# Level 0's attention, cross attention and routing, and level 1's cross attention and routing, as pipelines over eight chains

## What was changed

Two stretches of the program are replaced by a new stage kind, `flow`: one for level 0 (attention, norm, cross attention, norm, routing), one for level 1 (cross attention, norm, routing). A flow has eight visits, one for each chain of each group, and goes in ticks; each tick has one sequence in its scores, the one before in its transposes and the one before that in its value products. Every other step of a chain has a fixed slot (two slots in a tick) counted from the tick in which its visit starts, so the steps after one chain's attention are issued during the next chains' sequences. The eight banks of PSUM are divided anew: two for scores, two for transposes or keyed scores, one each for the value products and for sums or spreads, two for everything else. Filler is issued only in ticks that have no sequence at any stage. The routing of the last group, parts of which ran inside the expert stage before, is finished in the flow, and it takes its gates by the same formula as other groups. The flow code also holds steps for level 2 and 3, which `FLOWS = (0, 1,)` leaves unused.

The program's order, the slots and the banks:

```diff
     out = []
     for part in range(len(MIXTURES) + 1):
+        if part in (1,):
+            for g in range(GROUPS):
+                out += sequence(f"mixed {part - 1}", g)
         if part == 1:
-            for g in range(GROUPS):
-                out += sequence("mixed", g)
             out.append(dict(kind="layers", name="L1_layers"))
-        for g in range(GROUPS):
+        if part in FLOWS:
+            out.append(dict(kind="flow", name=f"flow{part}", flow=part))
+        for g in range(GROUPS) if part not in FLOWS else ():
             out += sequence(part, g)
         if part < len(MIXTURES):
             out.append(MIXTURES[part])
     return out
...
+LANES = 2 * CHAINS
+FLOWS = (0, 1,)
+PART_OF = {"L0_attn": 0, "L1_xattn": 1, "L2_attn": 2, "L2_a1": 2, "L2_a2": 2, "L3_attn": 2, "L3_ffn": 2}
...
+def routing_steps(route, at, pairs):
+
+    count = at + 1 + pairs
+    return [(at, "logits", route)] + [(at + 1 + i, "choose", route) for i in range(pairs)] + \
+        [(count, "count", route), (count + 1, "rows", route), (count + 1, "gate", route)] + \
+        [(count + i, "number", route) for i in range(4)] + [(count + 4, "divide", route)]
+
+
+def crossed_steps(name, at):
+
+    return [(at - 3, "x_keys", name), (at - 1, "x_queries", name), (at, "x_scores", name), (at + 1, "x_norm", name),
+            (at + 2, "x_turn", name), (at + 3, "x_out", name), (at + 4, "squares", name + "_ln"),
+            (at + 5, "variance", name + "_ln")]
+
+
+HEAD = [(-6, "keys", None), (-5, "queries", None), (-4, "values", None), (12, "out", None)]
...
+STEPS = {
+    "L0_attn": HEAD + [(13, "centre", "L0_attn_ln"), (14, "variance", "L0_attn_ln")] + crossed_steps("L0_xattn", 16)
+    + routing_steps("L0_route", 22, 6),
+    "L1_xattn": HEAD + [(13, "squares", "L1_xattn_ln"), (14, "variance", "L1_xattn_ln")] + routing_steps("L1_route", 15, 6),
...
+def flow_visits(flow):
+
+    if flow < 2:
+        return [(("L0_attn", "L1_xattn")[flow], g, c) for g in range(GROUPS) for c in range(CHAINS)]
...
+class Flow:
+
+
+
+    def __init__(self, flow):
+        self.flow = flow
+        self.visits = [(stage_of(name, g, "mha"), c) for name, g, c in flow_visits(flow)]
+        last = max(slot for name, _, _ in flow_visits(flow)[-1:] for slot, _, _ in STEPS[name])
+        self.ticks = range(-3, PER * (len(self.visits) - 1) + last // 2 + 1)
+
+    def item(self, n):
+        if 0 <= n < PER * len(self.visits):
+            st, c = self.visits[n // PER]
+            return st, c, n % PER
+        return None
+
+    def due(self, slot):
+        out = []
+        for v, (st, c) in enumerate(self.visits):
+            for at, step, of in STEPS[untagged(st["name"])[0]]:
+                if 2 * PER * v + at == slot:
+                    out.append((step, of, st, c))
+        return out
...
         psum = [ctx.enter_context(nc.psum_tensor(f"bank{i}", [P, 512], F32)) for i in range(8)]
         banks = Banks(psum, {"flow": range(8), "scores": (0, 1, 2, 3), "turned": (4, 5), "attend": (6,), "wide": (7,),
                              "head": (4, 5), "first": (0, 1, 2), "second": (3, 4, 5),
+                             "front": (0, 1), "back": (2, 3), "sums": (4,), "rows": (5,), "work": (6, 7),
                              "item_scores": (0, 1), "item_turned": (2,), "item_out": (3,), "layer": (4, 5, 6, 7)})
```

TensorE's part (keys, queries, values, output, norms, cross attention and routing are functions called by `others`):

```diff
+                def flow(stage, second, then):
+                    drain(second)
+                    flow = Flow(stage["flow"])
+                    item = flow.item
...
+                    def scores_and_keys(t, rows):
+                        back = BACK_ROWS if rows == FRONT_ROWS else FRONT_ROWS
+                        now, prev = item(t), item(t - 1)
+                        if prev and not keyed(prev[0]):
+                            prev = None
+                        if now:
+                            st, c, s = now
+                            n, nk = st["name"], st["nk"]
+                            if s == 0 and rows == FRONT_ROWS:
+                                queries_arrived(st, c)
+                            for r in rows:
+                                b = bank(("scores", n, c, s, r), ("row_max" if keyed(st) else "probs", (n, c, s, r)), "front")
+                                if st["mask"]:
+                                    nc.tensor.matmul(b[:, 0:4 * nk], identb[:], mask[st["mask"]][:].unsqueeze(1)
+                                                     .to_broadcast([P, 4, P]), start=True, stop=False)
+                        if prev:
+                            st, c, s = prev
+                            for r in back:
+                                bank(("keyed", st["name"], c, s, r), ("probsT", (st["name"], c, s, r)), "back")
+                        for j in range(4):
...
+                        for j in range(4):
+                            if now:
+                                st, c, s = now
+                                n, nk = st["name"], st["nk"]
+                                for r in rows:
+                                    g32 = slice(32 * r, 32 * r + 32)
+                                    b = banks.where(("scores", n, c, s, r))
+                                    if st["D"] == 32:
+                                        ins = nc.tensor.matmul(b[:, j * nk:(j + 1) * nk], q4[c][g32, j, s * P:(s + 1) * P],
+                                                               k4[c][g32, j, s * nk:(s + 1) * nk], start=True, stop=True)
+                                        if j == 3:
+                                            ins.then_inc(*made("scores", (n, c, s, r)))
+                                    elif j == 0:
+                                        nc.tensor.matmul(b[:, 0:4 * nk], B["q"][c][g32, s * P:(s + 1) * P],
+                                                         km[c][g32, s, :, 0:nk], start=not st["mask"], stop=True
+                                                         ).then_inc(*made("scores", (n, c, s, r)))
...
+                    for t in flow.ticks:
+                        now, prev, past = item(t), item(t - 1), item(t - 2)
+                        scores_and_keys(t, FRONT_ROWS)
+                        if prev and keyed(prev[0]):
+                            turn_tops(*prev)
+                        if past and keyed(past[0]):
+                            totals(t - 2, *past)
+                        if past and not keyed(past[0]):
+                            turn_spread(t - 2, *past)
+                        if prev and keyed(prev[0]):
+                            shift(*prev, BACK_ROWS)
+                        if past:
+                            attend(t - 2, *past)
+                        if prev and not keyed(prev[0]):
+                            turn(t - 1, *prev, FRONT_ROWS)
+                        if not (now or prev or past):
+                            warm(6, "front")
+                        others(2 * t)
+                        scores_and_keys(t, BACK_ROWS)
+                        if prev and keyed(prev[0]):
+                            shift(*prev, FRONT_ROWS)
+                        if prev and not keyed(prev[0]):
+                            turn(t - 1, *prev, BACK_ROWS)
+                        if not (now or prev or past):
+                            warm(6, "back")
+                        others(2 * t + 1)
```

ScalarE's part:

```diff
+                def flow(stage, second, then):
+                    drain(second)
+                    flow = Flow(stage["flow"])
+                    item = flow.item
...
+                    def exps(t, st, c, s, rows):
+                        n, nk = st["name"], st["nk"]
+                        if rows == FRONT_ROWS:
+                            attended(t - 2)
+                        if st["rel"] and rows == BACK_ROWS:
+                            act.wait_ge(*have("near_shift", (n, c, s)))
+                            nc.scalar.activation(nearexp[t % 2][:], nearexp[t % 2][:], ACT.Exp
+                                                 ).then_inc(*made("near_exp", (n, c, s)))
+                        for r in rows:
+                            act.wait_ge(*have("row_max", (n, c, s, rows[-1] if st["rel"] else r)))
+                            for j in range(4):
+                                ins = nc.scalar.activation(probs[t % 2][:, r, j, 0:nk],
+                                                           banks.where(("scores", n, c, s, r))[:, j * nk:(j + 1) * nk], ACT.Exp,
+                                                           bias=rowmax[t % 2][:, 4 * r + j:4 * r + j + 1],
+                                                           accum_out=expsum[t % 2][:, 4 * r + j:4 * r + j + 1])
+                            ins.then_inc(*made("probs", (n, c, s, r)))
...
+                    for t in flow.ticks:
+                        now, prev, past = item(t), item(t - 1), item(t - 2)
+                        if past and not keyed(past[0]):
+                            take_spread(t - 2, *past)
```

(138 more changed lines are left out.)

793 lines of the change are left out of this document (762 added, 31 removed).

## The program it belongs to

```python
    # level 0: attention with 16 heads of 8 and rotary positions, causal
    Q = split_heads(x @ Wq); K = split_heads(x @ Wk); V = split_heads(x @ Wv)
    Q = _rope(Q); K = _rope(K)
    scores = jnp.einsum('bhqd,bhkd->bhqk', Q, K) / jnp.sqrt(jnp.float32(d_k))
    scores = jnp.where(causal[None, None], scores, -jnp.inf)
    attn = jax.nn.softmax(scores, axis=-1)
    out = jnp.einsum('bhqk,bhkd->bhqd', attn, V)
    return out.transpose(0, 2, 1, 3).reshape(B, S, D) @ Wo
    ...
    # level 0: cross attention with one head of 128 over 77 context tokens
    scores = jnp.einsum('bqe,bke->bqk', q, k)
    attn = jax.nn.softmax(scores, axis=-1)
    out = jnp.einsum('bqk,bke->bqe', attn, v)
    ...
    # level 1: cross attention with 16 heads of 8 over 77 context tokens
    attn = jnp.einsum('bqhd,bkhd->bhqk', Q, K) * SCALE
    attn = jax.nn.softmax(attn, axis=-1)
    O = jnp.einsum('bhqk,bkhd->bqhd', attn, V).reshape(B, xN, DIM)
    return O @ Wo.T
    ...
    # both mixtures: the two best of 8 experts for each token
    logits = xf @ Wr
    topk_p, topk_i = jax.lax.top_k(jax.nn.softmax(logits, axis=-1), TOP_K)
    ...
    x = _layernorm(x + _L0_attn_ref(x, ...))
    x = _layernorm(x + _L0_xattn_ref(x, ctx_512, ctx_512, ...))
    x = _layernorm(x + _L0_ffn_ref(x, ...))
    x = _layernorm(x + _L1_attn_ref(x, ...))
    x = _layernorm(x + _L1_xattn_ref(x, ctx_512, ...))
    x = _layernorm(x + _L1_ffn_ref(x, ...))
```

## The kernel as it stood

| what | value |
|---|---|
| time, median of 3 | 4634.23 us (4632.75 to 4649.03) |
| the profiled execution's own time | 4654.29 us |
| span of the profile | 4652.3 us |
| busy share of the span: TensorE, VectorE, ScalarE, GpSimd | 89%, 51%, 51%, 11% |
| mean granted TensorE clock | 0.949 of full speed |
| level 0's four groups, attention to routing | about 45 to 500 us of the span |
| level 1's cross attention and routing | about 1635 to 1995 us of the span |

### Profiler output for the unedited kernel

The page is one execution under the profiler, slowest core; times in us unless marked ns, Lnnn a source line. Parts: engine busy times, 40 slices in busy tenths (PEclk is TensorE's granted clock), DMA queues, the critical chain, the costliest instruction groups (busy, mean ns, idle before and its releaser), DMA issues.

```text
span 4652.3 us, 93259 instructions
## 1 busy us (share of the span) xinstructions
PE 4136.7 (89%) x35521; PEld 2445.4 (53%) x35521; DVE 2363.7 (51%) x6356; ACT 2364.6 (51%) x7477; POOL 534.5 (11%) x623
## 2 busy tenths in 40 slices
PE   7888997999999998888998888988899888998896
PEld 3444593555555466665544555445455454454592
DVE  5655325767666533354534555355553645446423
ACT  4656443666766643323544564454644546445342
POOL 0011250000000002152100002000110001100250
PEclk9999998999999997798999999999999999999897
DMA  5000271000000000063000000000000000000272
GB/s 223 18 13 13 76 225 51 8 8 8 8 8 8 1 5 18 16 185 96 15 15 10 1 10 23 14 10 6 10 26 15 1 6 15 6 2 1 76 228 72
DMA packets 109493, 179.94 MB, mean 39 GB/s; under 512 B 13536, under 2 KB 72160, under 8 KB 108928
## 3 DMA queue, kind: packets, MB, share of 16 engines
q1 hardware_dynamic: 94272, 143.84, 10.1%
q0 software_dynamic: 13632, 28.04, 1.7%
q10 hardware_dynamic: 1152, 2.10, 0.1%
HBM read 121.38 MB, written 52.54 MB: 37 GB/s over the span
## 4 chain that ended last, share of the span: by engine, by line
PE 62%; DVE 17%; ACT 12%; issue 4%; DMA 2%; SPq 1%; POOL 1%; DVEq 0%; POOLq 0%; ACTq 0%
PE bank L928 4%; PE bank L769 4%; PE bank L1367 3%; PE bank L802 3%; PE bank L1378 3%; PE bank L1082 3%; PE bank L1066 3%; PE bank L1539 2%; PE bank L945 2%; PE bank L776 2%; ACT probsT L1833 2%; ACT probsT L1700 2%; PE bank L790 2%; ACT work L1766 2%; PE bank L914 2%
## 5 line engine op out<-in xcount | busy, mean ns | idle before, releaser
L1766 ACT ACTIVATE work<-bank,rowmax 128x128 f32<-128x128 f32 x1536 | 538.2, 401 | 87.3 <-DVE rowmax L2341 87.3
L2221 DVE TENSOR_REDUCE rowmax<-bank 128x4 f32<-128x308 f32 (+1 forms) x512 | 277.4, 579 | 326.7 <-PE bank L1071 181.7
L1700 ACT ACTIVATE probsT<-bank 77x512 f32<-77x512 f32 (+1 forms) x512 | 276.9, 591 | 254.7 <-PE bank L1101 254.7
L769 PE MATMUL bank<-mask_causal,identb 128*128 128x512 bf16 x1387 | 372.8, 401 | 18.1 <-DVE qd L2183 8.7
L1766 ACT ACTIVATION_READ_ACCUMULATOR work<-bank,rowmax 128x1 f32 x1536 | 369.8, 241 | 0.0
L2341 DVE TENSOR_REDUCE rowmax<-bank 128x4 f32<-128x512 f32 x384 | 251.1, 686 | 197.8 <-PE bank L928 196.3
L945 PE MATMUL bank<-ident,work 128*128 128x128 f32 x1536 | 237.4, 286 | 89.5 <-DVE probsT L2407 86.2
L3053 POOL COPY spread<-small 128x2 f32<-128x2 f32 x48 | 9.2, 192 | 2246.2 <-ACT spreadT L1980 2207.5
L945 PEld LDWEIGHTS bank<-ident,work 128*128 128x128 f32 x1536 | 176.3, 144 | 169.3 <-DVE probsT L2407 130.5
L3074 POOL DMA_INDIRECT pair_rows<-qd,dest x234 | 224.3, 958 | 242.4 <-DVE qd L2916 194.2
L1833 ACT ACTIVATE probsT<-bank,rowmax 128x128 f32<-128x128 f32 x512 | 180.5, 363 | 120.9 <-DVE rowmax L2495 119.4
(11 more groups left out here) (403 smaller groups left out, 8630.7 us busy)
## 6 DMA issues: line engine op xcount, KB each, us to landing
slot<-in_w_L_ffn SPq DMA_DIRECT2D x78, 578.0 KB
expert_rows<-slot SPq DMA_DIRECT2D x36, 516.0 KB, 6.5
slot<-in_w_L_ffn SPq DMA_DIRECT2D x39, 450.0 KB
qd<-expert_rows SPq DMA_DIRECT2D x117, 129.0 KB
slot<-in_w_stream SPq DMA_DIRECT2D x25, 512.0 KB
back<-pair_rows SPq DMA_DIRECT2D x24, 512.0 KB, 4.3
pair_rows<-qd,dest POOLq DMA_INDIRECT x234
small<-in_w_small SPq DMA_DIRECT2D x1, 2354.5 KB, 8.7
```

The lines of the kernel that those rows point to most:

```text
L769: nc.tensor.matmul(b[:], identb[:], mask["causal"][:].unsqueeze(1).to_broadcast([P, 4, P]), start=True, stop=True)
L1700: nc.scalar.activation(probsT[t % 2][0:nk, r, :, :], banks.where(("keyed", n, c, s, r))[0:nk, :] .rearrange("p (j t) -> p j t", j=4), ACT. ...
L1766: ins = nc.scalar.activation(out, raw, ACT.Exp, bias=top, accum_out=expsum[t % 2][:, 4 * r + j:4 * r + j + 1])
L2221: V.tensor_reduce(rowmax[t % 2][:, 4 * r:4 * r + 4], banks.where(("scores", n, c, s, r))[:, 0:4 * nk] .rearrange("p (j k) -> p j k", j=4), ...
```

## Timing with the edit

Slower: a run takes 2.0% more time than it did.

The changed kernel takes 4727.77 us (median of 10 runs, 4706.91 to 4748.49) against 4633.51 us: a ratio of 1.020, 95% interval 1.0175 to 1.0226. It is 94 us slower; 99 us faster was forecast. The profiled span went from 4652.3 to 4735.0 us. The profiled execution of the kernel before was 21 us slower than its median, that of the changed kernel 9 us, so differences of some 10 us between single traces are not safe.

The account below looks back on a forecast made before the run. The prediction took level 0 to be bound by its serial loop between engines and level 1 by nearly full TensorE at the high clock. 4634 - 35 - 70 = 4529, stated as 4535 us, between 4440 and 4645.

Parts of the forecast that it names:

- a gain of 35 us: Level 0 as a pipeline: 374 us of ticks and 40 us of tail, 414 against 440 us, plus some deferred routing gone.
- a gain of 70 us: Level 1's cross attention as a pipeline: 240 us of ticks and 45 of lead and tail against some 355 us.
- Removing the inner crossings and hiding norms, cross attention and routing: Level 0: three inner crossings go, other steps hide under the next chain's sequences; about 50 us of each 110 us group.
- A tick of 11.7 us in level 0: Level 0: half tick's serial loop 5.3 us, nearer 5.9 with in-order waits of chores; 11.7 us a tick, 374 for 32.
- The tail of 40 us: Level 0: 40 us after the 32 ticks' 374 us, making 414 against 440 us.
- The saving that the prediction saw in the last group's routing: Level 0: part of the last group's deferred routing also gone, counted within the 35 us gain.
- A tick of 7.5 us in level 1: Level 1's cross attention: 7.5 us a tick at the high clock level, with chores and bank waits; 240 us of ticks.
- the strongest way to the other side: TensorE without filler stays at 1.2 GHz through level 1's pipeline, level 0 gains nothing: 4720 us; slower side given 0.12.

## Afterwards

### Why the prediction was wrong

**The main cause.** The pipeline removed level 0's crossings, the stretches of about 50 us between the attention of one group and that of the next, and gave the same time back, and more, in each tick. With two PSUM banks for the scores instead of four, TensorE cannot issue the next pair of scores before ScalarE has exponentiated the last one (51.7 us of TensorE's waits), and ScalarE's front half waits for value products that it does not need. A sequence takes 11.8 us in a quiet tick, the one of a chain's four with few chores, instead of 7.2, and 13.9 in the mean. With three score banks and that wait removed the quiet tick took 8.8 us, level 0 ended at 560.1 us as in the kernel before (561.0; 615.4 in the changed kernel), and the kernel was 48 of the 94 us faster. In level 1 the cause is the granted clock of TensorE: 0.62 over the pipeline against 0.79 before; eight filler matmuls a tick, which add 1.8 us of work, brought it to 0.95 and level 1 from 1478.5 to 1448.0 us. With level 1 left in its old order the kernel took 4691.94 us, so level 0 costs about 56 us and level 1 about 36.

Two terms of the forecast failed. For level 0 a gain of 35 us was forecast and the trace shows a loss of 54; 69 of these 89 us are the ticks. For level 1 a gain of 70 us was forecast and the trace shows a loss of 23 (the runs' times some 36); 92 of these 93 us are the ticks.

**Removing the inner crossings and hiding norms, cross attention and routing: right, and too little.** The 50 us gaps are gone: the exponentials run from 52 to 495 us without one. But the 32 sequences take 443.2 us where they took 410.8 with the gaps.

**A tick of 11.7 us in level 0: the first step that failed.** The serial loop through the engines was summed at 10.6 us, and its size was right: at the full clock the quietest ticks take 10.9, though the front half waits for value products (1.06 us) where the sum had a row maximum (0.69). For the chores that wait in order the sum allowed some 1.1 us a tick. Of four ticks of a chain one is quiet; the others, mostly 13 to 18 us, carry chores in the loop and in part the low clock, so the mean is 13.9 us and 32 ticks are 443 us instead of 374. The chain of waits through such a tick, 298.84 to 316.32 us, shows what stands in it:

```profile
307.39 0.59 ACT part L2694
...
308.00 0.63 ACT part L2698
308.63 0.49 ACT sq L2675
309.12 0.50 ACT x L2676
...
309.66 1.34 PE bank L932 x8
311.00 0.97 PE bank L1729 x2
311.97 2.01 PE bank L1748 x4
```

Four steps of two norms on ScalarE come between the exponentials and a chore on TensorE, the context's keys and values for the cross attention (L932), and only then do the masks (L1729) and scores (L1748) of the next pair start, by now at the low clock (0.97 and 2.01 us; at the high clock the pair's scores took 1.13 and its masks 0.61). In order, a chore costs its own time in the loop and not only on its engine. How the excess over 11.7 us divides between chores and clock was not separated; filler that raised level 0's clock from 0.85 to 0.93 ended it 17 us earlier.

"Consistent bubbles" on the engine that should be saturated can mean too little SBUF or PSUM for the next tile, says the Trainium skill, page "Perfetto Trace Analysis", section "Optimization Strategy". The trace agrees: 50 waits of about 1 us at the same line. Without the needless wait, a third bank was worth another 33 to 38 us.

**The tail of 40 us: too short.** From the last exponential to the expert stage's first matmul the pipeline took 55 us (495 to 550) where the kernel before took 37. The saving that the prediction saw in the last group's routing did not come: its steps, part of which had run inside the expert stage, now all stand ahead of that stage.

**A tick of 7.5 us in level 1: the second step that failed, by its clock.** The tick was summed at the high level, from sequences read as 5.0 us at 2.4 GHz and 8.5 at 1.2 GHz, which took 5.3 and 9.0. At the high level it was right: with the clock at 0.95 the tick was 9.2 us with filler, of which one tick measured both ways at the full clock gives 1.84 to the filler, so 7.4 without it, by subtraction. The kernel did not get that level. At the granted 0.62 a tick was 10.4 us, 332 us for 32 where 240 were in the sum. The prediction named this as the strongest way to the other side, 4720 us with level 1 at the low clock and level 0 gaining nothing, and gave the slower side 0.12. That 4720 lies so close to the measured 4727.77 us is partly luck: it had 12.5 us for a tick of level 1, which took 10.4, and no loss in level 0, which lost 54. The trace of the kernel before had shown the danger: its clock fell to 0.50 in the same stage, with the same matmuls, and stayed there while TensorE was busy for 29.87 of 30 us. Nor would the high level have been free: over 32 ticks the filler that held it adds about 59 us, an estimate from the 1.84 us, and with it level 1 took 1448.0 us, as in its old order (1448.5).

Activity releases the clock and an idle stretch lowers it, says the Trainium skill, page "TensorE: Matmul & The Clock Gate", section "What's actually happening". By that rule a denser pipeline would hold the high level; here the trace does not agree, with 65 of 70 us busy at 0.50 behind two waits of about 1 us, while with full-width filler in the ticks the level came back.

**What stays open.** With both mended, three score banks without the needless wait and filler in level 1, the kernel took 4663.42 us, 24 us above the kernel before as measured beside it, although in its trace the two stretches were 8 us shorter than in the trace of that kernel. The difference lies in the rest of the span, 2657.0 us against 2635.8; why it varies was not tried.

### What to carry to other kernels

A pipeline is priced by its loaded ticks: write down the serial loop between the engines with the number of buffers that each tile has, add the chores that stand in order inside it, and take the mean over a whole round, not the quiet tick. Buffers taken from the inner loop to make room for more stages can cost as much as the gaps that they close; a third score bank and one wait less gave back all 54 us that level 0 had lost. Where filler kept the clock up, a plan without filler is priced at both clock levels before it is called a gain.

### What was not expected of the hardware

TensorE at 1.2 GHz stayed there while it was busy for 65 of 70 us, mostly with the small matmuls of the keyed attention (32 or 77 rows against the filler's 128). Eight matmuls of 128x512 bf16 a tick, about 1.8 us of some 9, took the mean granted clock of that stage from 0.62 to 0.95. In that run the clock fell at the same two waits of 1.04 and 1.01 us (1690.1 us) and was back at 1.00 from 1704 to 1710 us, after the first four filler matmuls had started at 1701.99 us. What in the filler brought the level back was not separated.
